# The score maxima of the first four heads move from the start of attention into the last token step

## The edit

The last token step loads Q and K of the first four heads (batch 0, whose rows have been stored long before), and computes all 64 maxima of group 0: two in each of units 2 to 7, in the two PSUM banks of the second product, then one behind each of 52 tiles of that product, in the four banks of the first product. TensorE waits for the first twelve maxima before the rows begin. Q and K of these heads lie where the token stage holds x of even steps and the normed x; these two, the maxima and their semaphores now live through both stages, and the weight stage uses the same memory for its ternary rows. The attention stage starts with group 0 itself; in units 0 to 12 of group 0 five maxima of group 1 are computed per unit instead of four. The constant rows become a quarter as long, are set by GpSimd instead of VectorE, and are broadcast by the DMA.

```diff
@@ -91,7 +91,7 @@
         wproj = sb("wproj_rows", [P, CD, F])
         t1 = sb("ternary_fc_rows", [P, CF, D], F16)
-        t2 = sb("ternary_proj_rows", [P, CD, F], F16)
+        t2 = keep["pair"][:].rearrange("p s i d -> p (s i d)").bitcast(F16).rearrange("p (a f) -> p a f", a=CD)
         id32 = keep["id32"]
...
@@ -297,6 +297,10 @@
         rc = sb("qkv_scale", [P, 2, 4])
         st = sb("hidden_stats", [P, 8, 4])
+        kT0 = keep["xs0"][:].rearrange("p i d -> p (i d)").bitcast(F16).rearrange("p (h l) -> p h l", h=HG)
+        qT0 = keep["x2"][:].rearrange("p i d -> p (i d)").bitcast(F16).rearrange("p (h l) -> p h l", h=HG)
+        mx = keep["mx"]
+        x_full, max_done, qk_loaded = keep["x_full"], keep["max_done"], keep["qk_loaded"]
         cen = sqacc[:, BANK:2 * BANK]
@@ -339,18 +343,46 @@
             return t if isinstance(t, int) else t[0] * t[1] + t[2]
+        def maxima_of_unit(t, j):
+            return range(2 * (j - 2), 2 * (j - 2) + 2) if t == STEPS - 1 and j >= 2 else ()
+        def maxima_of_row(t, i, f):
+            place = CF * i + f - 4
+            return (12 + place,) if t == STEPS - 1 and 0 <= place < PER_GROUP - 12 else ()
+        def maximum_bank(r):
+            return psC[:, r % 2, :] if r < 12 else psA[:, r % 4, :]
+        def head_tile_half(r):
+            return r // (2 * KT_N), r % (2 * KT_N) // 2, r % 2
         def batch(t):
             return t // 2 if isinstance(t, int) else t[0] + t[2] // 2
         @block.sync
         def _(sp):
-            sp.dma_start(xs[:, 0], x_v[0]).then_inc(x_loaded[0], 16)
+            sp.dma_start(xs[0][:], x_v[0]).then_inc(x_loaded[0], 16)
+            def load_first_heads():
+                rows_of = stack_dram[0].rearrange("t e -> (t e)")
+                sp.wait_ge(y_stored[0], 16 * STEPS // 2)
+                sp.wait_ge(t_full, 4 * STEPS)
+                for k in range(2):
+                    sp.wait_ge(stack_stored[k], 16 * 4)
+                for h in range(HG):
+                    load_head(sp, rows_of, kT0[:, h, :], qT0[:, h, :], h, qk_loaded[0][h])
             def body(t, s, has_next):
                 if has_next:
                     nxt = shift(t, 1)
                     wait(sp, y_stored[1 - s], turn(nxt, 16))
-                    sp.dma_start(xs[:, 1 - s], x_v[at(nxt)]).then_inc(x_loaded[1 - s], 16)
+                    sp.dma_start(xs[1 - s][:], x_v[at(nxt)]).then_inc(x_loaded[1 - s], 16)
+                if not has_next:
+                    load_first_heads()
                 for i in range(4):
@@ -359,7 +391,7 @@
                         sp.dma_start(v_v[batch(t)][V_ROW:P, i, :], vrow[V_ROW:P, i % 2, :]).then_inc(v_stored[i % 2], 16)
                 sp.wait_ge(y_ready, lin(t, 4, 4))
-                sp.dma_start(yx_v[at(t)], xs[:, s]).then_inc(y_stored[s], 16)
+                sp.dma_start(yx_v[at(t)], xs[s][:]).then_inc(y_stored[s], 16)
...
@@ -461,6 +493,12 @@
                 nc.vector.tensor_tensor(sqacc[:, 0:BANK], sqacc[:, 0:BANK], sqacc[:, BANK:2 * BANK],
                                         ALU.add).then_inc(sq_folded, 1)
+            def maximum(r):
+                h, tile, kh = head_tile_half(r)
+                dve.wait_ge(x_full, r + 1)
+                nc.vector.tensor_reduce(mx[:, 0, h, tile, kh:kh + 1], maximum_bank(r), axis=AX.X,
+                                        op=ALU.max).then_inc(max_done, 1)
@@ -483,7 +521,11 @@
                     for u in qkv_of[j][1:]:
                         low_qkv(t, s, u)
+                    for r in maxima_of_unit(t, j):
+                        maximum(r)
+                for f in range(CF):
+                    for r in maxima_of_row(t, 0, f):
+                        maximum(r)
@@ -507,6 +549,9 @@
                 link(nc.vector.scalar_tensor_tensor(st[:, 7, :], rs, S["gamma12"], ratio, ALU.mult, ALU.mult))
                 for i in range(4):
+                    for f in range(CF if i else 0):
+                        for r in maxima_of_row(t, i, f):
+                            maximum(r)
                     dve.wait_ge(y_full, lin(t, 4, i + 1))
...
@@ -627,6 +672,19 @@
                 last.then_inc(st_full, 1)
+            def max_scores(t, r):
+                h, tile, kh = head_tile_half(r)
+                if r % (2 * KT_N) == 0:
+                    pe.wait_ge(qk_loaded[0][h], 32)
+                if r < 12:
+                    wait(pe, max_done, r - 1)
+                elif r < 16:
+                    pe.wait_ge(g_ready, lin(t, UNITS1, UNITS1))
+                else:
+                    pe.wait_ge(max_done, r - 3)
+                nc.tensor.matmul(maximum_bank(r), qT0[0:STACK, h, tile * P:(tile + 1) * P],
+                                 kT0[0:STACK, h, kh * BANK:(kh + 1) * BANK], start=True, stop=True).then_inc(x_full, 1)
             def body(t, s, has_next):
@@ -642,6 +700,10 @@
                     for u in qkv_of[j]:
                         project_qkv(t, s, u)
+                    for r in maxima_of_unit(t, j):
+                        max_scores(t, r)
+                if not has_next:
+                    pe.wait_ge(max_done, 12)
@@ -652,7 +714,10 @@
                                                     keep["t2T"][:, f, :], start=(f == 0 and k == 0),
                                                     stop=(f == CF - 1 and k == 1))
-                    last.then_inc(y_full, 1)
+                        if f == CF - 1:
+                            last.then_inc(y_full, 1)
+                        for r in maxima_of_row(t, i, f):
+                            max_scores(t, r)
                     if i == 0:
@@ -662,7 +727,11 @@
+def load_head(sp, rows_of, k_dst, q_dst, head, loaded):
+    wide = 4 * DH
+    for dst, section, begin in ((k_dst, H * L * wide, 0), (q_dst, 0, DH)):
+        first = section + head * L * wide + begin
+        sp.dma_start_transpose(dst, rows_of[first:first + L * wide].rearrange("(r c) -> r c", c=wide)).then_inc(loaded, 16)
@@ -697,8 +766,9 @@
         sb = lambda name, shape, dt=F32: ctx.enter_context(nc.sbuf_tensor(name, shape, dt))
         sem = lambda name: ctx.enter_context(nc.semaphore(name))
-        qT = sb("q_stackT", [P, 4, HG, L], F16)
-        kT = sb("k_stackT", [P, 4, HG, L], F16)
+        in_half = lambda tile: tile[:].rearrange("p i d -> p (i d)").bitcast(F16).rearrange("p (h l) -> p h l", h=HG)
+        qT = [in_half(keep["x2"])] + [sb(f"q_stackT{k}", [P, HG, L], F16)[:] for k in range(1, 4)]
+        kT = [in_half(keep["xs0"])] + [sb(f"k_stackT{k}", [P, HG, L], F16)[:] for k in range(1, 4)]
         v = sb("v_rows", [P, 2, HG, KT_N, DH])
...
@@ -763,8 +833,6 @@
         def groups(eng, body):
-            body(-2, range(X_LATE, UNITS))
-            body(-1, range(UNITS))
             for g in range(GROUPS):
@@ -781,6 +849,8 @@
         def maxima(g, w):
+            if g == 0 and w < X_LATE:
+                return [(1, r) if r < PER_GROUP else None for r in range(5 * w, 5 * w + 5)]
             ahead, first = (1, w + UNITS - X_LATE) if w < X_LATE else (2, w - X_LATE)
@@ -788,18 +858,14 @@
         def _(sp):
             def load_qk(n, h):
-                rows_of = flat[batch(n)]
                 wait(sp, s_full, lin(n, PER_GROUP, -3 * PER_GROUP))
-                for dst, section, begin in ((kT, H * L * wide, 0), (qT, 0, DH)):
-                    first = section + (slot(n, 4) * HG + h) * L * wide + begin
-                    sp.dma_start_transpose(dst[:, slot(n, 4), h, :],
-                                           rows_of[first:first + L * wide].rearrange("(r c) -> r c", c=wide)
-                                           ).then_inc(qk_loaded[slot(n, 2)][h], 16)
+                load_head(sp, flat[batch(n)], kT[slot(n, 4)][:, h, :], qT[slot(n, 4)][:, h, :], slot(n, 4) * HG + h,
+                          qk_loaded[slot(n, 2)][h])
             def load_ones(n):
                 for h in range(HG):
                     sp.wait_ge(qk_loaded[slot(n, 2)][h], turn(n, 32) + 32)
-                sp.dma_start(kT[STACK:AUG, slot(n, 4)].rearrange("a h l -> a (h l)"), ones[:]).then_inc(ones_loaded[slot(n, 2)], 16)
+                sp.dma_start(kT[slot(n, 4)][STACK:AUG], ones[:].unsqueeze(1).to_broadcast([2, HG, L])).then_inc(ones_loaded[slot(n, 2)], 16)
...
@@ -855,10 +921,14 @@
                         spread(*due(SPREAD, g, w))
-            for h in range(HG):
-                load_qk(0, h)
             sp.wait_ge(ones_set, 1)
             load_ones(0)
+            load_qk(1, 0)
+            load_v(0)
+            load_maxima(0)
+            for h in range(1, HG):
+                load_qk(1, h)
+            load_ones(1)
             groups(sp, body)
@@ -907,6 +977,7 @@
                         normalise(*due(NORMALISE, g, w))
+            nc.gpsimd.memset(ones[:], AUG_UNIT).then_inc(ones_set, 1)
             groups(pool, body)
...
@@ -1015,6 +1085,8 @@
                                                    ALU.mult, ALU.add).then_inc(summed, 1)
+            negate(0)
+            split_rows(0)
```

(44 more changed lines are left out.)

## The computation

```python
xn = layernorm(x)
qkv = einsum('bld,ed->ble', xn, W_qkv).reshape(b, 3, H, L, D_H)
scores = einsum('bhqd,bhkd->bhqk', Q, K) * D_H ** -0.5
attn = softmax(scores) @ V, projected by W_o
ffn = bitlinear(gelu(bitlinear(xn, w_fc)), w_proj)   # 8-bit activations, ternary weights
out = x + attn + ffn
```

## Where the time went without the edit

| | before |
|---|---|
| time, median of 3 (us) | 3440.56 (3439.92 to 3441.74) |
| profiled execution: its time / its span (us) | 3441.16 / 3439.4 |
| granted TensorE clock, mean | 0.981 |
| TensorE busy | 3313.1 us, 96% |
| VectorE busy | 2424.7 us, 70% |
| ScalarE busy | 1989.6 us, 58% |
| GpSimd busy | 1966.8 us, 57% |
| TensorE's part in the chain that ended last | 46% |
| maxima on VectorE: 2048 reductions | 1275.6 us, 682 ns each |

### Its profile

One profiled execution on the slowest core, in us unless ns is written; L12 is line 12 of the kernel. 1 busy time (PEld: TensorE's weight loads), 2 busy tenths in 40 slices (PEclk: granted clock), 3 DMA queues, 4 the chain that ended last, 5 costly groups with the idle time before them and its releaser, 6 DMA issues.

```text
span 3439.4 us, 47929 instructions
## 1 busy us (share of the span) xinstructions
PE 3313.1 (96%) x17648; PEld 1371.8 (40%) x17648; DVE 2424.7 (70%) x3450; ACT 1989.6 (58%) x2949; POOL 1966.8 (57%) x690
## 2 busy tenths in 40 slices
PE   3899999999999999989999999999999999999788
PEld 2444444444444444442333333333333333333233
DVE  6676666666666666668787777877877878776144
ACT  3444444444444444433787777877877878778411
POOL 0322232323232323223999999999999999999600
PEclk8899999999999999996999999999999999999999
DMA  4122222222222222224333333332333333331277
GB/s 169 71 71 94 84 87 78 89 89 89 78 82 94 85 82 78 86 71 84 71 72 79 76 74 71 78 77 67 83 72 67 85 70 67 85 73 42 92 261 255
DMA packets 375958, 307.64 MB, mean 89 GB/s; under 512 B 300672, under 2 KB 317056, under 8 KB 365440
## 3 DMA queue, kind: packets, MB, share of 16 engines
q1 hardware_dynamic: 375744, 304.69, 31.9%
HBM read 96.99 MB, written 139.46 MB: 69 GB/s over the span
## 4 chain that ended last, share of the span: by engine, by line
PE 46%; DMA 3%; DVE 2%; issue 1%; POOL 1%; ACT 1%; SPq 0%; POOLq 0%; ACTq 0%; DVEq 0%
PE es_for_maxima_and_scores L1058 14%; PE outputs L1049 14%; PE es_for_maxima_and_scores L1037 13%; PE misc L1082 5%; DMA k_stackT<-attention_scratch 2%; DMA out<-q_stackT 2%; DVE half_maxima L973 1%; POOL probs_sum L894 1%; PE es_for_maxima_and_scores L1115 1%; DVE q_stackT L1009 0%; ACT k_stackT L932 0%; ACT probs L926 0%; DVE q_stackT L1015 0%; DMA q_stackT<-stack_scratch 0%; PE misc L1066 0%
## 5 line engine op out<-in xcount | busy, mean ns | idle before, releaser
L973 DVE TENSOR_REDUCE half_maxima<-es_for_maxima_and_scores 128x1 f32<-128x512 f32 x2048 | 1275.6, 682 | 324.4 <-PE es_for_maxima_and_scores L1058 324.3
L926 ACT ACTIVATE probs<-es_for_maxima_and_scores,scalars 128x512 f32<-128x512 f32 x2048 | 1253.6, 692 | 379.7 <-PE es_for_maxima_and_scores L1037 377.2
L894 POOL TENSOR_TENSOR probs_sum<-probs_sum,probs 128x2048 f32<-128x2048 f32 x256 | 1164.0, 4547 | 27.8
L1058 PE MATMUL es_for_maxima_and_scores<-k_stackT,q_stackT 96*128 96x512 f16 x2048 | 800.4, 392 | 12.1 <-DMA q_stackT<-stack_scratch 11.1
L1037 PE MATMUL es_for_maxima_and_scores<-q_stackT,k_stackT 98*128 98x512 f16 x2048 | 778.2, 383 | 5.9 <-ACT probs L926 4.5
L1049 PE MATMUL outputs<-probs,v_rows 128*32 128x512 f32 x4096 | 541.1, 600 | 3.1 <-ACT probs L926 0.8
L402 POOL TENSOR_TENSOR gelu_sum<-gelu_sum,gelu_out 128x1024 f32<-128x1024 f32 x96 | 254.8, 2654 | 451.5 <-ACT gelu_out L577 451.5
L1058 PEld LDWEIGHTS es_for_maxima_and_scores<-k_stackT,q_stackT 96*128 96x128 f16 x2048 | 199.7, 98 | 603.9 <-DVE half_maxima L973 447.4
L640 PE MATMUL psA<-x_hi,ternary_fcT 128*128 128x512 f16 x1024 | 389.9, 381 | 1.4 <-DVE x_lo L448 1.4
L640 PE MATMUL psA<-x_lo,ternary_fcT 128*128 128x512 f16 x1024 | 389.8, 381 | 0.0
L652 PE MATMUL psC<-ternary_projT,h_lo 128*128 128x512 f16 x1024 | 388.0, 379 | 0.0
(11 more groups left out here) (126 smaller groups left out, 3175.8 us busy)
## 6 DMA issues: line engine op xcount, KB each, us to landing
stack_scratch<-hi_hi_lo_hi_rows SPq DMA_DIRECT2D x32, 1536.0 KB, 5.1
stack_scratch<-hi_hi_lo_hi_rows SPq DMA_DIRECT2D x32, 576.0 KB, 6.0
v_scratch<-v_rows_out SPq DMA_DIRECT2D x32, 576.0 KB, 6.9
x_rows<-in_L_attn_x SPq DMA_DIRECT2D x16, 1024.0 KB, 4.8
x_plus_ffn_scratch<-x_rows SPq DMA_DIRECT2D x16, 1024.0 KB, 3.9
v_rows<-v_scratch SPq DMA_DIRECT2D x32, 512.0 KB, 4.0
inverse_denominators<-denominators_scratch SPq DMA_DIRECT2D x256, 64.0 KB, 2.0
attention_scratch<-out_normed SPq DMA_DIRECT2D x64, 256.0 KB, 2.1
```

Source lines behind the costliest of these rows:

```text
L894: nc.gpsimd.tensor_tensor(acc[:, hf], pr[:, 0] if j == 1 else acc[:, hf], pr[:, j], ALU.add).then_inc(added, 1)
L926: nc.scalar.activation(pr[:, w % 8, h, :], psS[:, bank(g, HG * w + h), :], ACT.Exp, scale=keep["scal"]["escale"]).then_inc(exp_done, 1)
L973: nc.vector.tensor_reduce(mx[:, slot(n, 2), h, t, kh:kh + 1], psX[:, bank(n, r), :], axis=AX.X, op=ALU.max).then_inc(max_done, 1)
L1058: nc.tensor.matmul(psX[:, bank(n, r), :], qT[0:STACK, slot(n, 4), h, t * P:(t + 1) * P], kT[0:STACK, slot(n, 4), h, kh * BANK:(kh + 1) * B ...
```

## Forecast, written ahead of the run

TensorE was taken to bound the token steps and steady attention groups, but not the stage border. Terms: 43 saved there, minus 26 in the last step and 2.5 in group 0, about 15 us; forecast 3426 us, range 3417 to 3437.

## Measured

Run time stayed within half a per cent, down by 0.31%.

The kernel takes 3428.99 us (median of 10 runs, 3425.35 to 3431.93) against 3440.24 us before (median of 10, 3436.09 to 3441.90): the ratio is 0.9969, 95% interval 0.9959 to 0.9979, so 0.3% or 11.2 us faster.

What follows compares the result with a forecast made beforehand.

Steps and rivals of the forecast that it cites:

- 15 us and 3426: Whole kernel: 43 - 26 - 2.5 = about 15 us saved, giving 3426 us.
- 43 us go at the border: Between last token-stage store and first score: removing the row of VectorE maxima cuts 55.3 us to 12 us.
- The wait for the store (4.5 us) and the queue (5.1): Left at the border: store wait and stage start, about 4.5 us; unit rows, loads, V and maxima rows, about 5 us.
- the 2 us that were missing: At the border, 12 us were forecast to remain, with 2.5 us from the last load's issue to the score.
- 26 us come back in the last token step: Last token step grows: wait for the twelfth maximum 6 us, units 4, rows 16.
- The 6 us put down for the wait for the twelfth maximum: Before the last step's rows, TensorE waits 6 us for the twelfth maximum, behind a VectorE already late.
- The rows grow because VectorE's work doesn't fit: Second product's four rows: VectorE, busy 14.10 of 27.00 us, can't fit 31 us more, so rows outgrow TensorE's share.
- the 16 us: Forecast growth of the four rows of the second product in the last token step: 16 us.
- its stretch: The 27.00 us of the last step in which VectorE was counted busy for 14.10 us.
- Group 0 costs 2.5 us more, twelve matmuls: First attention group: 76 maxima instead of 64, twelve matmuls on the bounding engine TensorE, 2.5 us.
- The clock might fall and stay down in the last step: Last step: stalls halve TensorE's clock, rows grow some 33 us more, kernel 3459 us; slower given 0.07.

## Review

### Why the prediction was right, and which term was off

The main cause of the outcome: at the start of attention a row of VectorE reductions stood alone, during which no score could begin. Without it, 41.1 us fewer pass from the last store to the first score, 33.2 of them for the 64 maxima alone; 30.2 us are paid back: the last token step is 24.8 us longer and the first attention group 5.4 us. Net this is 10.8 us in the traces and 11.2 us in the medians (3440.24 to 3428.99). The prediction said 15 us and 3426; time, direction and mechanism held, the sizes at the border and in group 0 were off, and one reason was wrong.

- *43 us go at the border.* 41.1 us went (55.3 to 14.2 us from the last store to the first score). That it is the reductions and not the wait for Q and K was tried: with the loads early and the 64 maxima back at the start of attention, 47.4 us pass, and the kernel is no faster than before (ratio 0.9993, 0.9983 to 1.0002). In that run 33.2 us of the 41.1 come back; 5.1 are the early loads of Q and K, and 2.8 maxima of group 1 that also stood there. The wait for the store (4.5 us) and the queue (5.1) came as forecast; the 2 us that were missing lie in the last load: the two maxima rows reach the first score 4.6 us behind their issue (1574.86 to 1579.47), and had taken 2.5 before. The queue had just sent two transposing loads and V ahead of them. With the maxima back at the start of attention the same load went out 36 us behind those and took 2.6 us, which points to the loads in flight as the cause of the 2 us; they weren't separated.
- *26 us come back in the last token step.* 24.8 us came back, and with the 64 maxima left out the step is 88.0 us, as before. The 6 us put down for the wait for the twelfth maximum measured 6.4. It is on the path: with ten maxima ahead of the rows and 54 in them, the wait is gone and the step 6.2 us shorter.
- *The rows grow because VectorE's work doesn't fit.* This reason was wrong, and that the 16 us were right (31.1 to 46.8 us from the first row to the store) is luck. Reductions of 64 instead of 512 columns shortened the step by 1.2 us, 2.5 if the longer half clock of that run is allowed for. TensorE's own matmuls are the payback: the 52 in the rows at 0.216 us are 11.2 us, the half clock behind the wait 1.3, waits for VectorE 2.4, together 14.9 of 15.7. VectorE's reductions run beside TensorE's tiles, one per 0.60 us against 0.65 us for two matmuls of the product and one for a maximum; only the two additions of a row (1.5 us) put VectorE behind, at 11.0 us a row against 10.4. The forecast had taken its stretch too early: 8.2 of the 14.1 us of VectorE's work in it belonged to the units, and were paid for already by the 6 us of waiting. From the end of that wait to the store VectorE was busy for 39.0 us and TensorE for 42.8 of 46.8.
- *Group 0 costs 2.5 us more, twelve matmuls.* It cost 5.4 us (53.6 to 59.1). This is the term that was mis-sized. The forecast took TensorE for the bounding engine with five maxima per unit as with four. A unit with four takes 2.85 us before; with five matmuls for maxima, but reductions of 64 columns, 3.07 us; and in the changed kernel 3.31 us, which is VectorE's five reductions (3.08) and the gap until TensorE has the next maximum ready (0.23). So a fifth maximum costs 0.22 us on TensorE, 2.6 us for twelve, the size that was forecast, and 0.24 us more on VectorE, 2.9 us. Group 0 as a whole says the same: with the short reductions it takes 56.1 us, and without the twelve maxima 54.9, of which 1.0 is a wait that only that run has. The fifth reduction turned a unit bound by TensorE into one bound by VectorE.
- *The clock might fall and stay down in the last step.* It fell only behind the 6.4 us wait: 0.50 granted (1.2 GHz) for 2.5 us, then 1.00 (2.4 GHz) through the rows.

The timeline in the middle of group 0 shows the pace, in the kernel before (four reductions each 2.85 us) and in the changed kernel; the tiles of the score matmuls are left out:

```profile
1608.89 2.48 DVE L973 TENSOR_REDUCE half_maxima<-es_for_maxima_and_scores 128x1 f32<-128x512 f32 x4 [0.36 <-PE es_for_maxima_and_scores L1058]
1611.74 2.48 DVE L973 TENSOR_REDUCE half_maxima<-es_for_maxima_and_scores 128x1 f32<-128x512 f32 x4 [0.37 <-PE es_for_maxima_and_scores L1058]
```

```profile
1600.51 3.08 DVE L1044 TENSOR_REDUCE half_maxima<-es_for_maxima_and_scores 128x1 f32<-128x512 f32 x5 [0.23 <-PE es_for_maxima_and_scores L1130]
...
1603.39 0.39 PE L1130 MATMUL es_for_maxima_and_scores<-k_stackT,q_stackT 96*128 96x512 f16 x1
...
1603.82 3.08 DVE L1044 TENSOR_REDUCE half_maxima<-es_for_maxima_and_scores 128x1 f32<-128x512 f32 x5 [0.23 <-PE es_for_maxima_and_scores L1130]
...
1605.16 0.10 PEld L1130 LDWEIGHTS es_for_maxima_and_scores<-k_stackT,q_stackT 96*128 96x128 f16 x1 [0.44 <-DVE half_maxima L1044]
```

Five reductions start at 1600.51 and the next five at 1603.82, and the idle time in front of a weight load (0.44 us at 1605.16) ends with a maximum. The Trainium skill's page "VectorE: DVE Perf Modes" says in its section on the perf-mode tier table that a reduction has only the 1× mode, from PSUM or SBUF. The traces agree as far as they go: 0.60 to 0.62 us per 512 columns wherever reductions followed each other, in both stages, and only fewer columns (0.22 us for 64) made one shorter; all of these read PSUM, so no run here shows one from SBUF.

What stays open: whether, and by which of them, the loads ahead of it made the last load 2 us longer, and 0.9 of the 24.8 us in the last step (its 64 matmuls, the wait, the half clock and the waits in the rows make 23.9).

### What to carry to other kernels

Work that no one can start without (here maxima before the first score) costs its full length where it stands alone, and only its share of the bounding engine where it is laid beside other work: 33.2 us at the border came back as 24.8 us in the step, 13.8 of them matmuls and 6.4 a wait that could be avoided. When laying it in, compare what each engine has to do in one turn of the loop, all of its work counted: a reduction of 0.60 us beside 0.65 us of matmuls cost almost nothing (2.4 us of waits in four rows), a fifth one in a unit of 2.85 us made it 3.31. And look at what a stage boundary inside the step waits for: 6.4 us of the payback were one wait behind an engine that was late already, and moving two maxima behind it took 6.2 us off the step.

### What the runs showed of the hardware

Two waits, of 6.4 and 5.4 us, in the middle of a step that kept TensorE busy cost more than their own length, by an estimate 1.3 and 2.5 us more (half of the time at the low clock). With TensorE idle from 1512 to 1518.5 us the granted clock was 0.50 in the next 2.5 us, where matmuls of 512 columns started 0.43 us apart, and then 1.00, where they started 0.216 us apart; in the run with reductions of 64 columns, behind 5.4 us of waiting, the 0.50 lasted 5.0 us. Where the wait was taken away, the clock was 1.00 at the same place. The Trainium skill's page "TensorE: Matmul & The Clock Gate" states in its section "Wait — 56ns, not 53.3ns?" that starts of back-to-back matmuls are N ÷ 1.2 GHz apart at the low clock and N ÷ 2.4 GHz plus about 2.5 ns at the high one, 426.7 and 215.7 ns for 512 columns; the traces agree with 0.43 and 0.216 us.
